# A Mamba block with a mixture of experts: from all experts to the two chosen, and one scan a step

## The chip, the cores and the metric

The kernel runs on one core of a Trainium2 chip. The metric is the device time of one execution in microseconds (us). The core has five engines that work side by side and meet through semaphores: PE (TensorE, matrix products and transposes into PSUM), DVE (VectorE), ACT (ScalarE), POOL (GpSimd, which has no access to PSUM) and SP (SyncE, which issues most transfers). Each engine takes its own instructions in order. SBUF is the working memory, and PSUM holds eight banks of 128 x 512 fp32.

## The reference, cut to what matters

The input x is (4, 128, 16, 16): 4 images, 128 channels, 256 positions, so 1024 tokens of 128 channels.

```python
def mamba(x, ...):                       # 16 sequences (4 images x 4 chunks of 32 channels), 256 positions
    xi, z = split(x @ in_proj)           # 64 channels each
    xc = silu(conv4(xi) + conv_b)
    dt, Bs, Cs = split(xc @ x_proj)      # 2, 16, 16
    dt = softplus(dt @ dt_proj + dt_proj_b)
    def step(h, (dt_t, B_t, C_t, x_t)):  # over the 256 positions; h: 64 channels x 16 states
        h = exp(dt_t * A) * h + (dt_t * x_t) * B_t
        return h, sum over the states of h * C_t
    y = (ys + xc * D) * silu(z)
    return y @ out_proj

x = x + proj(layer_norm(mamba(layer_norm(ln(x))) + skip))
t = tokens(x); n = layer_norm(t)
logits = n @ router                      # 16 experts
weights = softmax of the top two logits; all the others 0
for e in 16 experts:
    out += weights[:, e] * ((silu(n @ gate[e]) * (n @ up[e])) @ down[e])   # 128 -> 256 -> 128
return t + out
```

All in fp32. The reference runs every token through every expert and weighs 14 of 16 results with zero.

## The kernel before, in words

**Layout.** Channels lie on the 128 partitions and tokens along the free axis, in two halves of 512 tokens (`N`), which are two images each. Two chunks of 64 inner channels share the partitions, so the Mamba block has 4 groups (`GROUPS`: two halves times two pairs of chunks), each 128 x 512.

**Front.** Two layer norms, the input projections, a convolution of four taps on DVE and the softplus, of which DVE evaluates a polynomial (`softplus(gr, i)`, six operations for each group). Beside it the gate and up weights are loaded in 16 chunks of 256 KB and split into a rounded part and a rest (`W_hi`, `W_lo`, type fp32r): ACT and DVE round (lines 363 and 609), POOL subtracts (line 266).

**Scan.** 64 steps (`STEPS`), one for each of 16 states of each group. In step k PE spreads the state's row of B and of C over all partitions (`spread_b`, `spread_c`, into PSUM), ACT copies B to SBUF (`copy_b`) and computes the decay exp(dt A) into SBUF (`decay`), POOL multiplies u = dtx times B (`scan_input`), and DVE runs the recurrence along the positions (`scan`, line 650: two instructions of 256 columns, one for each image), weighs the state with C (`weigh`) and PE adds it up in PSUM with an identity product (`sum_state`). In odd steps up to step 49 DVE makes u itself (`on_dve`, line 638). From step 48 on the states are added by POOL (`add_state`). In the first `WARM_STEPS` = 8 steps PE does two idle products (`keep_warm`) in each.

**Back.** `back(hb, i)` is a list of 13 items for each half: output projection, skip, two layer norms, projection, residual, router, top two, weights. For half 0 its items are spread over steps 33 to 47 (`BACK_PE`, `BACK_ACT`, `BACK_DVE`: offset in steps to item), for half 1 over expert slots 15 to 27. Steps 50 to 63 run inside the first 14 expert slots (`beside`).

**Experts.** 64 slots: 2 halves x 16 experts x 2 halves of the hidden width. All 512 tokens of the half go through each expert. The tokens are scaled by the expert's weight before the up product (`scale_tokens`). Gate and up are each three fp32r products (hi x hi, hi x lo, lo x hi: `product`), down is one fp32 product in half 0 and three fp32r products in half 1. ACT takes tanh for the silu, DVE multiplies twice (`gate`, `hidden`), ACT and POOL split tokens and hidden values. The order on each engine is written out by hand; the waits are on semaphores, each counted up by one kind of instruction.

Of the kernel before, what the change touches and what calls it, by code (L numbers as in the profile page):

```python
# [6 lines left out]
P = 128  # L16
# [27 lines left out]
LAST_RESTS = 4
WARM_STEPS = 8

BACK_PE = {1: 1, 2: 2, 3: 3, 6: 5, 7: 6, 8: 7, 11: 9, 13: 11}
BACK_ACT = {3: 3, 4: 4, 8: 7, 9: 8, 11: 9, 12: 10, 14: 12}
BACK_DVE = {0: 0, 1: 1, 2: 2, 5: 4, 6: 5, 7: 6, 10: 8, 11: 9, 12: 10, 14: 12}
LATE = (3, 7, 11)  # L50
ITEMS = 13

F32, F32R, U32 = mybir.dt.float32, mybir.dt.float32r, mybir.dt.uint32
ALU, ACT = mybir.AluOpType, mybir.ActivationFunctionType

# [11 lines left out]
def build(nc, x, params, gate_w, up_w, down_w, out):  # L67
    with ExitStack() as ctx:
# [5 lines left out]
        STATE_SUM = (7, 6, 6)  # L74
        BACK = ((4, 5), (2, 3))
        YSUM, SPREAD = 6, 7
        GATE, UP = (4, 0), (5, 1)

        def b_bank(k):
            return (2, 1)[k % 2] if k < LEAD_END else 2  # L80

        def c_bank(k):
            return (3, 0)[k % 2] if k < LEAD_END else 3

        def on_dve(k):
            return k < LEAD_END and k % 2 == 1

        def copies(k):
            return sum(1 for j in range(k) if not on_dve(j))
# [10 lines left out]
        W_hi = [sb("Wg_hi", [P, E, F], F32R), sb("Wu_hi", [P, E, F], F32R)]  # L100
        W_lo = [sb("Wg_lo", [P, E, F], F32R), sb("Wu_lo", [P, E, F], F32R)]
        Wd = sb("Wd", [P, E, FH, C])
# [3 lines left out]
        ident = sb("ident", [P, P])  # L106
        iota_e = sb("iota_e", [P, BLK, E])
        sel = sb("sel", [P, NS, P], F32R)
        sel_e = sb("sel_e", [P // 2, E], F32R)
# [8 lines left out]
        y = sb("y", [P, GROUPS, N])  # L118

        top = sb("top", [P, BLK, 8])  # L120
        topi = sb("topi", [P, BLK, 8], U32)
        topf = sb("topf", [P, BLK, 2])
        w01 = sb("w01", [P, BLK, 2])
        e1 = sb("e1", [P, BLK, 1])
        cpad = sb("cpad", [P, BLK, P // 2])
        CE = sb("CE", [P // 2, HALVES, N], F32R)

        tn_hi = sb("tn_hi", [P, HALVES, N], F32R)
        tn_lo = sb("tn_lo", [P, HALVES, N], F32R)
        xs_hi = sb("xs_hi", [P, 2, N], F32R)  # L130
        xs_lo = sb("xs_lo", [P, 2, N], F32R)

        with ExitStack() as scan_ctx:
            def scan_sb(name, shape, dt=F32):
                return scan_ctx.enter_context(nc.sbuf_tensor(name, shape, dt))
            ring = scan_sb("ring", [P, 3 + 3 + 3 + 3 + 3, N])
            dtx = scan_sb("dtx", [P, GROUPS, N])

            BC = scan_sb("BC", [P, GROUPS, N], F32R)
        u, Bs, h, hc, dA = (ring[:, 3 * i:3 * i + 3] for i in range(5))  # L140
        Wd_hi = sb("Wd_hi", [P, E, FH, C], F32R)
        Wd_lo = sb("Wd_lo", [P, E, FH, C], F32R)
        hid_hi = sb("hid_hi", [P, 3, N], F32R)
        hid_lo = sb("hid_lo", [P, 3, N], F32R)

        xs = xc[:, 0, :]
        th = dt[:, 0:FH]
        hid = (y[:, 0:FH], zs[:, 0:FH])
# [3 lines left out]

        L = [chk[:, hb, 0:BLK * E].rearrange("p (b e) -> p b e", e=E) for hb in range(HALVES)]
        oh = [chk[:, hb, BLK * E:3 * BLK * E].rearrange("p (j b e) -> p j b e", j=2, e=E) for hb in range(HALVES)]
        tn = xm
        dtr = ring[0:DTK, 5:5 + GROUPS]
        lr = y
        lw = dtx

        stages = [ring[:, 9 + i] for i in range(4)] + [b[:, hb] for b in (sq, xm) for hb in range(HALVES)]  # L160

        def stage(c):
            return stages[c % STAGES].rearrange("p (e f) -> p e f", f=F)

        def weight_chunk(c):
            return c * WCH // E, slice(c * WCH % E, c * WCH % E + WCH)

        eps_in, eps, zero, mln2, rest_row = (cst[:, i:i + 1] for i in range(5))

        def p(name):  # L170
# [3 lines left out]

        names = ("uv_r x_in0 x_in1 par_in wd_in const0 const1 ident_r sel0 sel1 sel_r sele_r A_r cen_r sq_r mean_r var_r ln_r "
                 "rstd_r norm_r chk_r xi_r z_r tap0_r conv_r xc_r zs_r bc_r dtraw_r dtr_r dtp_r bch_r bcl_r abs_r lz_r lw_r "
                 "lq_r lp_r dt_r dtx_r pB pC Bs_r dA_r u_r scan_r hc_r red_r acc_r yg_r y_r op_r y2_r y3_r "
                 "pj_r x1_r tn_r tnh_r tnl_r lg_r L_r top_r topi_r topf_r dif_r ex_r sum_r w0_r w1_r eq_r ow_r ce_r "
                 "tr_r ceh_r cel_r ceb_r xs_r xsh_r xsl_r g_r up_r th_r m_r hid_r yd_r res_r out_d "
                 "w_hi w_hi2 w_lo wd_hi wd_lo hidh_r hidl_r rest0").split() + [f"w_in{c}" for c in range(CHUNKS_W)]
        S = {n: ctx.enter_context(nc.semaphore(n)) for n in names}


        def acc_count(k):
            return sum(1 for i in range(POOL0, k) if i % NS)

        step_at = {t * SCAN_SLOTS // (STEPS - LEAD_END): LEAD_END + t for t in range(STEPS - LEAD_END)}
        step_at[SCAN_SLOTS] = STEPS

        def beside(slot):
            return step_at.get(slot)

        def down_in_parts(slot):  # L200
            return FH * E <= slot < FH * (HALVES * E - 1)

        def down_chunk(slot):
            i = slot - SCAN_SLOTS - 3
            return i if i in range(E // 2) else None

        def back_item(slot):
            i = slot - SCAN_SLOTS - 1
            return i if i in range(ITEMS) and slot < FH * E else None
# [3 lines left out]
        @block.sync  # L213
        def _(sp):
            for hb in range(HALVES):
                sp.dma_start(X[:, hb, :].rearrange("p (b t) -> p b t", t=T),
                             x[2 * hb:2 * hb + 2].rearrange("b c t -> c b t")).then_inc(S[f"x_in{hb}"], 16)
            for c in range(CHUNKS_W):
                if c >= STAGES:
                    sp.wait_ge(S["w_lo"], c - STAGES + 1)  # L220
                elif c >= STAGES - HALVES:
                    sp.wait_ge(S["chk_r"], c - (STAGES - HALVES) + 1)
                elif c >= STAGES - 2 * HALVES:
                    sp.wait_ge(S["norm_r"], c - (STAGES - 2 * HALVES) + 1)
                w, es = weight_chunk(c)
                sp.dma_start(stage(c), (gate_w, up_w)[w][es].rearrange("e h f -> h e f"))\
                    .then_inc(S[f"w_in{c}"], 16)
                if c == STAGES - 1:
                    sp.dma_start(Wd[:], down_w.rearrange("e (f p) h -> p e f h", p=P)).then_inc(S["wd_in"], 16)
            for hb in range(HALVES):  # L230
                sp.wait_ge(S["res_r"], hb + 1)
                sp.dma_start(out[2 * hb:2 * hb + 2].rearrange("b c t -> c b t"),
                             X[:, hb, :].rearrange("p (b t) -> p b t", t=T)).then_inc(S["out_d"], 16)
            sp.wait_ge(S["out_d"], 16 * HALVES)

        @block.gpsimd
        def _(pool):
# [14 lines left out]
            for q in range(4):  # L252
# [5 lines left out]
            g.memset(cpad[:], 0.0).then_inc(S["const1"], 1)  # L258
            g.iota(iota_e[:], pattern=[[0, BLK], [1, E]], base=0, channel_multiplier=0,
                   allow_small_or_imprecise_dtypes=True).then_inc(S["const1"], 1)  # L260
# [4 lines left out]

            def split_rest(c):
                if c < ACT_ROUNDS:
                    pool.wait_ge(S["w_hi"], c + 1)
                else:
                    pool.wait_ge(S["w_hi2"], c - ACT_ROUNDS + 1)  # L270
                w, es = weight_chunk(c)
                g.tensor_tensor(W_lo[w][:, es], stage(c), W_hi[w][:, es].bitcast(F32), ALU.subtract)\
                    .then_inc(S["w_lo"], 1)

            for c in range(CHUNKS_W - LAST_RESTS):
                split_rest(c)
# [5 lines left out]
            def scan_input(k):  # L282
                if on_dve(k):
                    return
                pool.wait_ge(S["Bs_r"], copies(k) + 1)
                if k >= 3:
                    pool.wait_ge(S["scan_r"], 2 * (k - 2))
                g.tensor_tensor(u[:, k % 3], dtx[:, k // NS, :], Bs[:, copies(k) % 3], ALU.mult)\  # L288
                    .then_inc(S["u_r"], 1)

            def add_state(k):
                if k > POOL0:
                    pool.wait_ge(S["hc_r"], k + 1)
                    pool.wait_ge(S["acc_r"], acc_count(k))
                    g.tensor_tensor(y[:, k // NS, :], y[:, k // NS, :], hc[:, k % 3], ALU.add).then_inc(S["acc_r"], 1)  # L295

            def split_scaled(k):
                pool.wait_ge(S["xsh_r"], k + 1)
                if k >= 2:
                    pool.wait_ge(S["up_r"], FH * (k - 1))  # L300
# [757 lines left out]
```

## Time and profile before

| | |
|---|---|
| median of 3 runs | 392.16 us (391.69 to 392.66) |
| the profiled execution's own time | 393.7 us |
| its span, first to last instruction | 391.9 us |
| instructions | 3634 |
| PE busy | 341.5 us (87%) |
| DVE busy | 335.0 us (85%) |
| ACT busy | 196.7 us (50%) |
| POOL busy | 199.7 us (51%) |
| mean granted clock of PE | 0.869 |

The granted clock is given as a share of 2.4 GHz; PE has two levels, 1.00 and 0.50 (1.2 GHz), and other values are means over a stretch. A matmul's row in the timeline runs to its modelled end, so rows overlap and the distance between the starts of two rows tells more than their lengths; an fp32 product shows as two rows, an fp32r product or a transpose as one. An idle time in brackets stands before the instruction that ended it, with what released it.

### The profile page before, as it was taken

To read this page: it belongs to the slowest core of one execution; us is meant where nothing else is said; L and a number is where in the kernel's file an instruction comes from. 1 tells how busy PE (TensorE), PEld (TensorE's weight loads), DVE (VectorE), ACT (ScalarE), POOL (GpSimd) and SP (SyncE) were. 2 spreads that over 40 slices of the span, in tenths; PEclk is the share of its full clock that TensorE was granted. 3 is DMA by queue.
4 is the path that set the end of the run, shared out by engine and by line. 5 is a ranking of instruction groups with operands and counts; after the bars stand their busy time and mean duration, and the time that the engine had idled before them with its cause. 6 is when DMAs were issued, how large, how long until landed. Compare 5 with 4: busy or idle time off the path is not lost. (4 is left out here: it accounts for less than half of the span.)

```text
span 391.9 us, 3634 instructions
## 1 busy us (share of the span) xinstructions
PE 341.5 (87%) x986; PEld 174.5 (45%) x986; DVE 335.0 (85%) x518; ACT 196.7 (50%) x303; POOL 199.7 (51%) x167
## 2 busy tenths in 40 slices
PE   8693889997779878888879796799998999999996
PEld 5420544432222222234334333355565667777774
DVE  2699999779999999998999999997769687666774
ACT  3974622243433544463754445226793455666661
POOL 4447661224222331321467777754552277888882
PEclk9986555568865999985999989899999999999999
DMA  6592000000000000000000000000000000000000
GB/s 200 185 274 77 2 1 1 0 0 1 0 3 0 0 0 0 1 2 0 0 0 2 0 0 2 0 0 1 2 0 1 1 28 0 1 2 0 0 3 27
DMA packets 6644, 7.95 MB, mean 20 GB/s; under 512 B 352, under 2 KB 5472, under 8 KB 6624
## 3 DMA queue, kind: packets, MB, share of 16 engines
q1 hardware_dynamic: 6480, 7.34, 6.1%
q10 hardware_dynamic: 144, 0.38, 0.2%
q8 instruction: 8, 0.13, 0.1%
q14 instruction: 12, 0.10, 0.1%
HBM read 7.20 MB, written 0.52 MB: 20 GB/s over the span
## 5 line engine op out<-in xcount | busy, mean ns | idle before, releaser
L650 DVE TENSOR_TENSOR_SCAN ring<-ring 128x256 f32<-128x256 f32 x128 | 108.5, 887 | 0.0
L288 POOL TENSOR_TENSOR ring<-dtx,ring 128x512 f32<-128x512 f32 x39 | 56.4, 1447 | 99.0 <-ACT ring L441 66.1
L808 PE MATMUL bank<-BC,sel 64*128 64x512 f32 x128 | 56.5, 603 | 32.3 <-DVE ring L661 22.9
L447 ACT ACTIVATE ring<-dt,cst,A 128x512 f32<-128x512 f32 x64 | 51.3, 809 | 53.2 <-DVE ring L650 53.1
L512 ACT ACTIVATE dt<-bank,cst 128x512 f32<-128x512 f32 x64 | 43.9, 687 | 58.1 <-PE bank L808 58.1
L808 PE MATMUL bank<-ring,ident 128*128 128x512 f32 x96 | 71.4, 834 | 0.3 <-DVE y L670 0.2
L808 PEld LDWEIGHTS bank<-BC,sel 64*128 64x128 f32 x128 | 21.2, 220 | 103.9 <-DVE ring L661 56.1
L748 DVE SCALAR_TENSOR_TENSOR dt<-dt,bank 128x512 f32<-128x512 f32 x64 | 43.8, 684 | 26.4 <-ACT dt L512 26.4
L301 POOL TENSOR_TENSOR xs_lo<-xc,xs_hi 128x512 fp32r<-128x512 f32 x32 | 43.7, 1364 | 28.0 <-ACT xs_hi L499 28.0
L661 DVE TENSOR_TENSOR ring<-ring,bank 128x512 f32<-128x512 f32 x63 | 41.8, 663 | 3.8 <-PE bank L808 3.8
L441 ACT ACTIVATE ring<-bank 128x512 f32<-128x512 f32 x39 | 22.9, 587 | 28.7 <-PE bank L808 28.6
L938 PE MATMUL bank<-tn_hi,Wg_hi 128*128 128x512 f32 x64 | 32.1, 502 | 0.0
L938 PE MATMUL bank<-xs_hi,Wu_hi 128*128 128x512 f32 x64 | 27.8, 434 | 0.0
L295 POOL TENSOR_TENSOR y<-y,ring 128x512 f32<-128x512 f32 x15 | 19.3, 1287 | 14.9 <-DVE ring L661 14.9
L499 ACT ACTIVATE xs_hi<-xc 128x512 fp32r<-128x512 f32 x32 | 20.0, 625 | 13.1 <-DVE xc L744 13.1
L808 PE MATMUL bank<-xs_hi,Wu_lo 128*128 128x512 f32 x64 | 25.8, 404 | 0.0
L939 PE MATMUL bank<-xs_lo,Wu_hi 128*128 128x512 f32 x64 | 25.6, 399 | 0.0
L939 PE MATMUL bank<-tn_lo,Wg_hi 128*128 128x512 f32 x64 | 25.4, 397 | 0.0
L808 PE MATMUL bank<-tn_hi,Wg_lo 128*128 128x512 f32 x64 | 25.4, 397 | 0.0
L808 PEld LDWEIGHTS bank<-ring,ident 128*128 128x128 f32 x96 | 18.1, 236 | 15.9 <-issue 13.5
L333 POOL TENSOR_TENSOR hid_lo<-y,hid_hi 128x512 fp32r<-128x512 f32 x16 | 20.7, 1294 | 8.8 <-ACT hid_hi L506 8.8
L762 DVE TENSOR_TENSOR zs<-dt,bank 128x512 f32<-128x512 f32 x32 | 21.8, 682 | 2.8 <-DVE dt L748 0.4
(134 smaller groups left out, 563.3 us busy)
## 6 DMA issues: line engine op xcount, KB each, us to landing
ring<-gate_w SPq DMA_DIRECT2D x4, 256.0 KB, 5.0
ring<-up_w SPq DMA_DIRECT2D x4, 256.0 KB, 5.3
X<-x SPq DMA_DIRECT2D x2, 256.0 KB, 4.3
sq<-gate_w SPq DMA_DIRECT2D x2, 256.0 KB, 2.6
xm<-gate_w SPq DMA_DIRECT2D x2, 256.0 KB, 3.5
sq<-up_w SPq DMA_DIRECT2D x2, 256.0 KB, 3.0
xm<-up_w SPq DMA_DIRECT2D x2, 256.0 KB, 2.7
out<-X SPq DMA_DIRECT2D x2, 256.0 KB, 2.1
```

The source lines that it names most:

```text
L288: g.tensor_tensor(u[:, k % 3], dtx[:, k // NS, :], Bs[:, copies(k) % 3], ALU.mult)\
L301: g.tensor_tensor(xs_lo[:, k % 2, :], xs, xs_hi[:, k % 2, :].bitcast(F32), ALU.subtract)\
L441: a.activation(Bs[:, copies(k) % 3], bank[b_bank(k)][:], ACT.Copy).then_inc(S["Bs_r"], 1)
L447: a.activation(dA[:, k % 3], dt[:, k // NS, :], ACT.Exp, scale=A[:, s:s + 1], bias=zero)\
L512: a.activation(th[:, f, :], bank[GATE[f]][:], ACT.Tanh, scale=0.5, bias=zero).then_inc(S["th_r"], 1)
L650: v.tensor_tensor_scan(h[:, k % 3, t], dA[:, k % 3, t], u[:, k % 3, t], 0.0, ALU.mult, ALU.add).then_inc(S["scan_r"], 1)
L661: v.tensor_tensor(dst, h[:, k % 3], bank[c_bank(k)][:], ALU.mult).then_inc(S["hc_r"], 1)
L748: v.scalar_tensor_tensor(th[:, f, :], th[:, f, :], 1.0, bank[GATE[f]][:], ALU.add, ALU.mult)\
L762: v.tensor_tensor(hid[k % 2][:, f, :], th[:, f, :], bank[UP[f]][:], ALU.mult).then_inc(S["hid_r"], 1)
L808: return t.matmul(o, w, r, start=start, stop=stop).then_inc(S[name], 1)
L938: t.matmul(bank[b][:], w_hi, hi, start=first, stop=False)
L939: t.matmul(bank[b][:], w_hi, lo, start=False, stop=False)
```

## The change

**Scan.** The decay goes from SBUF to PSUM: two banks (`DECAY`), written by ACT, with the first column of each image set to zero once, so that one `tensor_tensor_scan` over 512 columns restarts at the second image by itself. POOL makes u in all 64 steps and no longer adds states; PE adds up all of them. B has one PSUM bank, and C one or two by step (`c_bank`). All 64 steps come before the experts. In PE's loop `spread_c(k + 1)` stands after `back`.

**Weights.** There are no hi/lo parts: gate and up lie side by side in one tensor (`Wgu`, 512 columns for each expert), loaded in two transfers, and down in one. All their products are fp32.

**Experts.** For each half, `place_rows` computes on DVE for each token and each of its two experts a row number in a table that is sorted by expert, where each expert's rows begin at a multiple of 128. The counts come from products with a triangle and with ones (`back` item 11). At most 23 tiles of 128 rows are needed for 1024 rows (`TILES`), and `owner` holds the expert of each tile. PE turns the normalised tokens to rows (`tok`), POOL scatters them to a DRAM table by eight indirect transfers (`send`), SP loads the table in four pieces. Then 46 tiles run: PE turns a tile (`turn`), reads its expert's number into a register (`value_load`), multiplies with that expert's slice of `Wgu` at a dynamic address (`gate_up`), turns the hidden values (`turn_hidden`) and multiplies them with the slice of `Wd` (`down`); ACT copies and takes tanh, DVE multiplies twice. The rows go to a second DRAM table, POOL gathers them by eight indirect transfers for each half (`fetch`), DVE weighs and adds the two rows of a token (`combine`), and PE turns the sums back. `back(1)` runs item by item in tiles 0 to 11. For half 0 the placing stands at step 48 and the eight scatters at steps 49 to 56.

```diff
-            def scan(k):
-                ...
-                for b in range(2):
-                    t = slice(b * T, (b + 1) * T)
-                    v.tensor_tensor_scan(h[:, k % 3, t], dA[:, k % 3, t], u[:, k % 3, t], 0.0,
-                                         ALU.mult, ALU.add).then_inc(S["scan_r"], 1)
+                v.tensor_tensor_scan(h[:, k % 3], bank[DECAY[k % 2]][:], u[:, k % 3], 0.0, ALU.mult, ALU.add)\
+                    .then_inc(S["scan_r"], 1)
...
+        def c_bank(k):
+            return 3 if k < NS // 2 or PAIRS * NS <= k < (PAIRS + 1) * NS + 2 else (3, 4)[k % 2]
...
+            for k in range(STEPS):            # PE
+                if k + 3 < STEPS:
+                    spread_b(k + 3, 2 if k < WARM_STEPS else 0)
+                if k >= 2:
+                    sum_state(k - 2)
+                back(0, BACK_PE.get(k - BACK_STEP))
+                if k + 1 < STEPS:
+                    spread_c(k + 1)
...
+            def send(hb, c):                  # POOL
+                ...
+                g.indirect_dma_start(out=rows_in[hb], out_offset=bass.IndirectOffsetOnAxis(ap=place[:, hb, c:c + 1], axis=0),
+                                     in_=tok[:, hb, b * P:(b + 1) * P], in_offset=None).then_inc(S[f"sent{hb}"], 16)
+            def fetch(hb, c):
+                if c == 0:
+                    pool.wait_ge(S[f"rows_out{hb}"], 16 * len(STORES))
+                    ...
+                g.indirect_dma_start(out=got[:, c, :], out_offset=None, in_=rows_out[hb],
+                                     in_offset=bass.IndirectOffsetOnAxis(ap=place[:, hb, c:c + 1], axis=0))\
+                    .then_inc(S[f"back{hb}"], 16)
...
+            def gate_up(n):                   # PE
+                ...
+                e = t.value_load(owner[0:1, hb, i:i + 1], min_val=0, max_val=E - 1)
+                pe.wait_ge(S["xt_r"], n + 1)
+                if n >= 2:
+                    pe.wait_ge(S["hid_r"], n - 1)
+                mm(bank[GATE_UP[n % 2]][:], xt[:, n % 2, :], Wgu[:, bass.ds(e * (2 * F), 2 * F)], "g_r")
...
+            for n in range(MOE_SLOTS + 3):
+                if n + 1 < MOE_SLOTS:
+                    turn(n + 1)
+                back(1, back_item(n))
+                if n < MOE_SLOTS:
+                    owners[n] = gate_up(n)
+                if n - 2 in range(MOE_SLOTS):
+                    turn_hidden(n - 2)
+                if n - 3 in range(MOE_SLOTS):
+                    down(n - 3, owners[n - 3])
...
+            for n in range(MOE_SLOTS + 3):    # ACT
+                if n + 1 < MOE_SLOTS:
+                    copy_turned(n + 1)
+                back(1, back_item(n))
+                if n < MOE_SLOTS:
+                    gate_tanh(n)
+                if n - 2 in range(MOE_SLOTS):
+                    copy_hidden(n - 2)
+                if n - 3 in range(MOE_SLOTS):
+                    copy_row(n - 3)
```

## Rows read from the trace of the kernel before

**Rows 1.** Stretches of the span: us, busy time (and count) by engine, PEclk, DMA share, GB/s.

```profile
48.30:84.40 36.10, 34.09 (x64) 15.18 (x63) 31.10 (x45) 9.50 (x14) 12.24 (x9) 0.50 0.00 0
84.40:141.80 57.40, 48.39 (x93) 14.89 (x92) 57.37 (x89) 25.31 (x35) 18.47 (x14) 0.79 0.00 1
...
200.20:257.00 56.80, 44.59 (x123) 22.08 (x122) 56.80 (x69) 24.34 (x37) 43.58 (x30) 0.91 0.00 1
257.00:388.60 131.60, 129.63 (x479) 85.62 (x477) 96.25 (x164) 76.32 (x125) 81.52 (x64) 1.00 0.01 3
```

The engines in these rows come in the order PE, PEld, DVE, ACT, POOL.

**Rows 2.** Groups by line and form: busy us, mean ns, idle before and releasers.

```profile
L650 DVE TENSOR_TENSOR_SCAN ring<-ring 128x256 f32<-128x256 f32 x128 | 108.5, 887 | 0.0
...
L447 ACT ACTIVATE ring<-dt,cst,A 128x512 f32<-128x512 f32 x64 | 51.3, 809 | 53.2 <-DVE ring L650 53.1
...
L661 DVE TENSOR_TENSOR ring<-ring,bank 128x512 f32<-128x512 f32 x63 | 41.8, 663 | 3.8 <-PE bank L808 3.8
...
L441 ACT ACTIVATE ring<-bank 128x512 f32<-128x512 f32 x39 | 22.9, 587 | 28.7 <-PE bank L808 28.6
...
L733 DVE TENSOR_TENSOR cpad<-chk 128x64 f32<-128x64 f32 x4 | 0.7, 221 | 0.1
```

**Rows 3.** Timeline, DVE and POOL in the scan: start us, us, instruction.

```profile
54.26 3.33 POOL L272 TENSOR_TENSOR Wu_lo<-xm,Wu_hi 128x512 fp32r<-128x512 f32 x2
54.78 3.37 DVE L650 TENSOR_TENSOR_SCAN ring<-ring 128x256 f32<-128x256 f32 x2
...
100.48 1.27 POOL L288 TENSOR_TENSOR ring<-dtx,ring 128x512 f32<-128x512 f32 x1 [4.24 <-DVE ring L650]
...
102.23 1.26 DVE L650 TENSOR_TENSOR_SCAN ring<-ring 128x256 f32<-128x256 f32 x2
103.41 0.66 DVE L661 TENSOR_TENSOR ring<-ring,bank 128x512 f32<-128x512 f32 x1
...
103.99 0.68 DVE L600 SCALAR_TENSOR_TENSOR y<-y,dt 128x512 f32<-128x512 f32 x1
```

**Rows 4.** Timeline of PE in the scan: B and C are spread by these products.

```profile
77.17 0.79 PE L808 MATMUL bank<-BC,sel 64*128 64x512 f32 x1
...
81.77 0.79 PE L808 MATMUL bank<-BC,sel 64*128 64x512 f32 x2
...
84.47 0.50 PE L808 MATMUL bank<-BC,sel 64*128 64x512 f32 x2
...
85.95 0.50 PE L808 MATMUL bank<-BC,sel 64*128 64x512 f32 x2
```

**Rows 5.** Timeline of the front, up to the first scan.

```profile
29.67 1.33 ACT L388 ACTIVATE dt<-dt,cst 128x512 f32<-128x512 f32 x2
...
33.87 1.75 DVE L587 TENSOR_TENSOR dtx<-dt 128x512 f32<-128x512 f32 x1
...
39.28 2.04 PE L808 MATMUL bank<-ring,par 5*128 5x512 f32 x2 [6.63 <-DVE BC L582]
...
40.50 0.69 DVE L604 SCALAR_TENSOR_TENSOR dt<-bank,y 128x512 f32<-128x512 f32 x1
...
48.31 2.77 DVE L650 TENSOR_TENSOR_SCAN ring<-ring 128x256 f32<-128x256 f32 x2
```

**Rows 6.** Timeline of PE, idle, expert stage and front; the transposes from the chain.

```profile
263.46 1.02 PE L808 MATMUL bank<-zs,Wd 128*128 128x512 f32 x2
264.41 1.08 PE L902 MATMUL bank<-y,par 128*64 128x512 f32 x4
...
298.55 0.63 PE bank L927 x4
...
9.90 2.84 PE L819 MATMUL bank<-mean_w 128*128 128x128 f32 x24
```

**Rows 7.** DMA issues (KB each, median us to landing) and the last instruction of the timeline.

```profile
out<-X SPq DMA_DIRECT2D x2, 256.0 KB, 2.1
...
388.63 0.69 DVE L753 TENSOR_TENSOR X<-X,bank 128x512 f32<-128x512 f32 x1 [1.57 <-PE bank L808]
```

More of the change, by code:

```diff
@@ L264, in _ @@
                             pattern=[[-1, P]], channel_multiplier=1).then_inc(S["ident_r"], 1)
[L266 to L276, printed above, removed]
+            g.memset(blank[:], 0.0).then_inc(S["blank_r"], 1)
+            g.memset(choice[:], 0.0).then_inc(S["one_r"], 1)
+            g.memset(ones[:], 1.0).then_inc(S["one_r"], 1)
+            pool.wait_ge(S["one_r"], 2)
+            g.affine_select(out=earlier[:], in_=ones[:], compare_op=ALU.is_gt, fill=0.0, base=0,
+                            pattern=[[1, P]], channel_multiplier=-1).then_inc(S["one_r"], 1)
             def scan_source(gr):
@@ L764, in _ @@
-            input_on_dve(1)
-            for k in range(SCAN0, SCAN1):
+                    v.tensor_tensor(w01[:, hb, 1, :], e1v, w01[:, hb, 0, :], ALU.mult).then_inc(S["w1_r"], 1)
+                if i == 11:
+                    place_rows(hb)
+            for k in range(STEPS):
                 scan(k)
@@ L774, in _ @@
                     finish_group(0)
[L775 to L798 removed]
+                if k == (PAIRS + 1) * NS + 3:
+                    finish_group(PAIRS)
@@ L799, in _, with result @@
+            def result(hb):
+                dve.wait_ge(S["sum_p"], hb + 1)
+                v.tensor_tensor(X[:, hb, :], X[:, hb, :], bank[BACK_TURN][:], ALU.add).then_inc(S["res_r"], 1)
+            for n in range(MOE_SLOTS):
+                back(1, back_item(n))
+                gate(n)
+                hidden(n)
+                if n == MOE_SLOTS - 4:
+                    combine(0)
+                if n == MOE_SLOTS - 2:
                     result(0)
+            combine(1)
             result(1)
@@ new lines, in back @@
+                    for d in range(1, BLK):
+                        t.matmul(rank, ones[:], choice[:, hb, (BLK - 1 - d) * E:(2 * BLK - 1 - d) * E], start=False,
+                                 stop=d == BLK - 1)
+                    for b in range(BLK):
+                        o = t.matmul(bank[bk[0]][:, 128:128 + E], ones[:], chosen[hb][:, b * E:(b + 1) * E],
+                                     start=b == 0, stop=b == BLK - 1)
+                    o.then_inc(S["rank_r"], 1)
+            for k in range(3):
+                spread_b(k)
@@ new lines, in sum_tokens @@
+            def sum_tokens(hb):
+                if hb:
+                    pe.wait_ge(S["res_r"], hb)
+                for b in range(BLK):
+                    pe.wait_ge(S["got_r"], BLK * hb + b + 1)
+                    o = t.transpose(bank[BACK_TURN][:, b * P:(b + 1) * P], got[:, b, :], ident[:])
+                o.then_inc(S["sum_p"], 1)
+            for name in ("wg_in", "wu_in", "wd_in"):
+                pe.wait_ge(S[name], 16)
+            pe.wait_ge(S["scan_r"], STEPS)
+            pe.wait_ge(S["Bs_r"], STEPS)
@@ L1015 @@
+            sum_tokens(1)
 def kernel(**inputs):
```

692 lines of the change are left out of this document (280 added, 412 removed).

## The prediction

> **What bounds the kernel now.** I read the busy times by stage first [rows 1]. In the scan (48.3 to about 257 us) DVE is the full engine: 57.37 of 57.4 us from 84.4 to 141.8, and 56.80 of 56.8 from 200.2 to 257, where scan steps and the first expert slots share it. In the last 131.6 us PE is busy for 129.63 at granted clock 1.00: the dense expert products bound that stage. Only 48.3 to 84.4 is bound otherwise: PE 34.09 of 36.10 at clock 0.50. Then the groups by line: the 256-column scans are the costliest, 128 of 887 ns [rows 2]. The timeline says why the mean is so high: a pair of scans takes 1.26 us alone, and 3.37 beside a 3.33 us GpSimd subtraction on two SBUF tensors; the weighing behind it, with one operand in PSUM, keeps 0.66 [rows 2, 3].
>
> **Front.** In the chain to the first scan the softplus of group 0 is released on ACT at about 30.4 (first half of a row that starts at 29.67), but DVE does weight roundings until 33.87, its square then takes 1.75 us, and dt is ready at 41.2 [rows 5]. Without roundings DVE starts at 30.4; the chain is one square, one tensor_scalar, four products, one BC rest, one maximum, eight operations of 0.6 to 0.7: dt at about 35.5. PE's idle 6.63 us before its last dt projection [rows 5] shrink to about 1. B now has one bank, so its first three copies go in single file (about 1.2 us more), then table load and decay as before: first scan at 41.6, not 48.31, so -6.7. The 6 MB of weights now go in at once and are needed only by the experts.
>
> **Steps 0 to 9: 36.1 us, as before.** While two idle products keep PE warm in each step, a step takes PE 4.60 us at half clock (77.17 to 81.77, [rows 4]). The same instructions stand in the new loop, so I carry over the stretch 48.30 to 84.40 whole. Below, the same work at full clock would be about 2.5 us a step (-11); above, nothing is added.
>
> **Steps 10 to 31.** Per step DVE does one 512 scan and one weighing; its own products into u, one every other step, go. A pair of 256 scans starts 1.18 before what follows, a weighing 0.58 [rows 3]. A single 512 scan is bounded by one wide tensor_tensor (0.58) and by the pair (1.26); nearest is the pair, with one fixed part less: 1.15. With 0.02 for reading PSUM, 1.75 a step. PE's step at full clock is 1.48 (84.47 to 85.95, [rows 4]), POOL's u 1.27 [rows 3], ACT's copy and decay 0.59 + 0.81 = 1.40 [rows 2]: all beneath 1.75, so DVE sets it. 22 x 1.75 = 38.5, plus 8 softplus operations x 0.6 and finish_group(0) 1.3: 44.6 (before: 57.4).
>
> **Steps 32 to 63.** 32 x 1.75 = 56.0. On DVE also: two finish_groups 2.6, seven wide operations of back(0) 4.6, some 35 narrow ones (routing and place_rows) x 0.18, by the 0.22 of a 64-wide one [rows 2], 6.3. New waits: in steps 32 to 49 C has a single bank, so PE may fill it for step k+1 only when step k is weighed, and PE's item of back(0) stands ahead of that in its queue. PE enters the iteration only when DVE is already at the item that waits for it: 1.48 for spreads and state sum, 0.95 for the item's matmul [rows 6], 0.2 to land: 2.6 of DVE idle, at six places (items 1, 2, 5, 6, 9, 11): 15.6. Behind the waiting DVE stand the next scan and, through it, decay and u. Last, eight scatters on POOL between its u. No row has an indirect DMA; the nearest lower row is no cost, the upper one the 2.1 us in which a store lands [rows 7]. I take 1.27, POOL's own instruction over 128 partitions. POOL then needs 2.54 a step instead of 1.75 for eight steps: 6.3. Stage: 90.8 plus about 1 for a stretch at half clock: 91.7. Scan over at 41.6 + 36.1 + 44.6 + 91.7 = 214.0.
>
> **Experts.** 46 tiles. PE per tile: three transposes of 0.16 (four in 0.63), gate and up in one fp32 matmul of 512 columns, 0.95 (263.46 to 264.41), and two of 128 columns at 2.84/12 = 0.24 [rows 6]: 1.9. ACT: three narrow copies and a tanh, each below the 0.59 of a 512-wide copy [rows 2]; DVE: two half-width operations below 0.66. Buffers are two to three deep and each engine's queue lags by a tile or more, so PE sets the pace. The register load of the expert's number has no row: below, nothing (PE's earlier products hide it); above, 2.1 us, the shortest landing of a transfer [rows 7], all of it exposed. I take 0.2 exposed, near the lower end, since the load stands behind a transpose and beside products that take 0.9 more: 2.1 a tile, 96.6 in all. The first twelve tiles carry back(1), a chain through PE, DVE and ACT: each item adds a 0.95 product to PE and waits for about two wide operations of 0.66: 2.4 each (0.95 if all the waits were hidden, 4.7 if it were waited for twice), 28.8. Half 1's rows must be scattered by tile 23: place_rows ends near tile 12, eight scatters and two landings take 15 us, eleven tiles 23: hidden; with scatters of 2.1 it is just hidden. Three drain iterations 1.6. Experts end at 341.0. They replace the expert work that before shared 200.2 to 257 and filled 257 to 388.6 [rows 1].
>
> **Tail.** Before, 3.3 us: add, store. Now: row copy 0.4, store 2.1, eight gathers x 1.27 = 10.2, landing 2.1, eight narrow DVE operations 1.9, transposes 0.3, the add 0.69, store 2.1 [rows 7], hand-overs 0.4: 20.2. Nothing runs beside it. With gathers of 0.4 it is 13, with 2.1 it is 27.
>
> The Trainium skill (DMA: Bandwidth & Descriptors, § Anatomy of one DMA — SWDGE (gpsimd) path) gives such a transfer a fixed 2.0 us or so, most of it the wait for the write's receipt. If that were paid by each scatter and gather in turn, the estimate would be 12 us longer; if the receipts overlap, the sum above stands. No row before has such a transfer.
>
> **Sum.** 41.6 + 36.1 + 44.6 + 91.7 + 127.0 + 20.2 = 361.2 of span, against 391.9; the profiled execution took 393.7, 1.8 more, and the median of the runs shown is 392.16, 1.5 less than that. So 361.2 + 1.8 - 1.5: **361 us**.
>
> **Rivals.**
> A, the forecast, about 361 (own range 343 to 382).
> B, the stalls don't come: PE is at full clock by the first steps (-11), back(0) hides (-12) and half of back(1) too (-14): 324. For it: PE's idle 6.63 us ahead of the scan shrink. Against: 36.1 us of dense PE work at 0.50 didn't lift the clock [rows 1, 4].
> C, slower: the expert stage runs at half clock. A tile of three transposes and three small fp32 products then costs PE twice 1.9, near 3.7: +71, 432. The 30.7 us saved are gone from 2.77 us a tile on. For it: back(1)'s waits open gaps on PE, and stretches with gaps had mean clocks of 0.79 to 0.91 [rows 1]. Against: 257 to 388.6 stayed at 1.00.
> The Trainium skill (TensorE: Matmul & The Clock Gate, § Part 4: PE-mode transpose) says the full clock doesn't come with transposes; a tile with three would be C's case. Four transposes among products ran at 0.16 each at 298.55, full speed [rows 6].
> D, slower too: the register load stands bare in each tile. At 1.2 us exposed a tile is 3.1: +46, 407; it decides from 0.87 exposed.
> E, the change doesn't do what it says for the scans: they still stretch beside GpSimd though decay is in PSUM. The mean pair now is 1.77 against 1.26 [rows 2, 3]: 64 x 0.5 = +32, 393.
>
> **Chances.** A 0.55, B 0.18, C 0.09, D 0.10, E 0.08. Faster by over 0.3% (about what a measurement here can tell from no change): A, B and the mild ends of D and E, 0.78; within it 0.04; slower 0.18. Eight in ten lie between 322 and 408: this leaves out C, the low end of B and the far end of D.
>
> **What would show it.** First scan near 41.6; its rows 1.15 and never longer beside POOL; scan starts 4.6 apart until step 8, then 1.75; DVE idle before back(0)'s items, released by PE; tiles 2.1 apart, PE the releaser; POOL issues 1.27 apart; 20 us from the last product to the end. The prediction fails if tiles take over 2.8, or if scans show lengths that follow POOL.

## The result, and the profile after

The changed kernel takes 362.44 us (median of 10 runs, 357.98 to 369.47), the kernel before 392.22; the ratio is 0.921 with an interval of 0.916 to 0.927. Ratios and the medians below leave disturbed executions out; without them the changed kernel's median is 360.8. The profiled execution took 360.7 us, its span is 358.8.

The forecast was 361 us. Stage by stage the sum holds less well than in total:

| stage | forecast, us | measured, us | difference |
|---|---|---|---|
| front, to the first scan | 41.6 | 42.8 | +1.2 |
| steps 0 to 9 | 36.1 | 26.2 | -9.9 |
| steps 10 to 31 | 44.6 | 49.7 | +5.1 |
| steps 32 to 63 | 91.7 | 100.5 | +8.8 |
| experts | 127.0 | 119.9 | -7.1 |
| tail | 20.2 | 19.7 | -0.5 |
| span | 361.2 | 358.8 | -2.4 |

The stretches of the changed kernel, with the columns of [rows 1] (us, then busy time and count of PE, weight loads, DVE, ACT, POOL, then granted clock, DMA share, GB/s):

```profile
0.00:42.80 42.80, 33.98 (x105) 16.21 (x106) 22.54 (x36) 28.63 (x44) 11.10 (x32) 0.84 0.78 239
42.80:69.00 26.20, 24.34 (x74) 11.39 (x73) 23.23 (x29) 13.10 (x21) 14.03 (x11) 0.87 0.00 1
69.00:118.70 49.70, 43.33 (x88) 13.29 (x88) 49.35 (x55) 29.06 (x45) 30.70 (x25) 0.76 0.00 0
118.70:186.30 67.60, 46.88 (x110) 18.47 (x110) 41.82 (x77) 26.70 (x43) 20.39 (x17) 0.75 0.00 0
186.30:219.30 33.00, 28.73 (x56) 9.05 (x57) 27.91 (x34) 17.75 (x26) 26.23 (x22) 0.74 0.21 62
219.30:258.40 39.10, 30.50 (x133) 17.03 (x131) 18.01 (x54) 21.50 (x53) 0.00 (x0) 0.96 0.00 1
258.40:339.10 80.70, 70.33 (x335) 44.59 (x334) 34.45 (x91) 40.88 (x142) 15.34 (x16) 0.94 0.23 68
339.10:358.80 19.70, 1.17 (x4) 0.73 (x4) 2.61 (x9) 0.28 (x1) 7.57 (x8) 0.52 0.20 63
```

Look for a full engine in each row. From 69 to 118.7 it is DVE (49.35 of 49.7). From 118.7 to 186.3 (steps 32 to 48) none is: DVE has 41.82 of 67.6, so 25.8 us go to waits; that is the largest loss in the new kernel. In the last row almost nothing works. The scan stage ends at 219.3 instead of about 257 [rows 1]; from there to the end the changed kernel takes 139.5 us and the kernel before 134.9, so the time was won up to the end of the scan and not behind it. (The kernel before did its first expert slots beside the scan.)

The groups that answer to those of [rows 2], from the page (busy us, mean ns of one, idle before):

```profile
L266 POOL TENSOR_TENSOR u<-dtx,Bs 128x512 f32<-128x512 f32 x64 | 83.1, 1301 | 74.4 <-ACT Bs L390 61.1
...
L565 DVE TENSOR_TENSOR_SCAN h<-bank,u 128x512 f32<-128x512 f32 x64 | 77.9, 1217 | 14.3 <-ACT bank L397 12.1
...
L573 DVE TENSOR_TENSOR hc<-h,bank 128x512 f32<-128x512 f32 x64 | 42.2, 661 | 3.8 <-PE bank L723 3.8
...
L282 POOL DMA_INDIRECT got<-rows_out,place x16 | 15.2, 949 | 65.1 <-DMA rows_out<-rows 60.8
L274 POOL DMA_INDIRECT rows_in<-tok,place x16 | 16.5, 1029 | 57.2 <-DVE place L608 53.9
```

64 scans of 1217 ns replace 128 of 887, and they no longer stretch: the shortest took 1206 ns, the longest 1225. That is 30.6 us of DVE saved (108.5 less 77.9).

### The profile page after: what moved, and what is told of

It reads as the page before. It is cut to its first block, busy times and chain, and to the rows that moved or that the text cites. A ratio compares the mean times of both kernels' runs of the same rounds, so it can differ in the third digit from the quotient of the medians.

```text
span 358.8 us, 3648 instructions
## 1 busy us (share of the span) xinstructions
PE 279.2 (78%) x898; PEld 130.8 (36%) x898; DVE 219.9 (61%) x380; ACT 177.9 (50%) x372; POOL 125.4 (35%) x128
## 3 DMA queue, kind: packets, MB, share of 16 engines
q0 software_dynamic: 1024, 2.10, 1.9%
## 4 chain that ended last, share of the span: by engine, by line
PE 28%; issue 10%; POOL 5%; ACT 4%; another core or an unknown queue 4%; DVE 3%; DMA 1%; POOLq 0%; ACTq 0%
PE bank L723 19%; PE bank L895 4%; PE bank L885 2%; POOL rows_in L274 2%; POOL got L282 2%; POOL u L266 1%; PE bank L867 1%; ACT hidt L458 1%; ACT L419 1%; DMA got<-rows_out,place 1%; ACT xt L445 1%; ACT sq L317 1%; PE bank L824 1%; PE bank L904 0%
## 5 line engine op out<-in xcount | busy, mean ns | idle before, releaser
L266 POOL TENSOR_TENSOR u<-dtx,Bs 128x512 f32<-128x512 f32 x64 | 83.1, 1301 | 74.4 <-ACT Bs L390 61.1
L723 PE MATMUL bank<-hc,ident 128*128 128x512 f32 x128 | 90.5, 798 | 0.0
L565 DVE TENSOR_TENSOR_SCAN h<-bank,u 128x512 f32<-128x512 f32 x64 | 77.9, 1217 | 14.3 <-ACT bank L397 12.1
L723 PE MATMUL bank<-BC,sel 64*128 64x512 f32 x128 | 45.2, 615 | 35.7 <-DVE hc L573 33.1
L390 ACT ACTIVATE Bs<-bank 128x512 f32<-128x512 f32 x64 | 38.2, 596 | 66.7 <-PE bank L723 66.2
L723 PE MATMUL bank<-Wgu,xt 128*128 x92 | 52.8, 657 | 2.7 <-issue 2.0
L397 ACT ACTIVATE bank<-dt,cst,A 128x510 f32<-128x510 f32 x64 | 49.5, 776 | 9.7 <-DVE h L565 9.7
L573 DVE TENSOR_TENSOR hc<-h,bank 128x512 f32<-128x512 f32 x64 | 42.2, 661 | 3.8 <-PE bank L723 3.8
L895 PE MATMUL bank<-Wd,hidt 128*128 x184 | 30.0, 288 | 3.5 <-issue 2.8
L723 PEld LDWEIGHTS bank<-hc,ident 128*128 128x128 f32 x128 | 23.8, 231 | 20.5 <-issue 18.6
L895 PEld LDWEIGHTS bank<-Wd,hidt 128*128 128x128 f32 x184 | 25.5, 200 | 4.6 <-issue 4.4
```

The costliest lines, as they stand in the source:

```text
L266: g.tensor_tensor(u[:, k % 3], dtx[:, k // NS, :], Bs[:, k % 3], ALU.mult).then_inc(S["u_r"], 1)
L390: a.activation(Bs[:, k % 3], bank[B_BANK][:], ACT.Copy).then_inc(S["Bs_r"], 1)
L397: a.activation(inner[0], inner[1], ACT.Exp, scale=A[:, s:s + 1], bias=zero).then_inc(S["dA_r"], 1)
L565: v.tensor_tensor_scan(h[:, k % 3], bank[DECAY[k % 2]][:], u[:, k % 3], 0.0, ALU.mult, ALU.add)\
L573: v.tensor_tensor(hc[:, k % 3], h[:, k % 3], bank[c_bank(k)][:], ALU.mult).then_inc(S["hc_r"], 1)
L723: return t.matmul(o, w, r, start=start, stop=stop).then_inc(S[name], 1)
```

## The experiments

Eleven kernels ran. Each edit is against the changed kernel, unless it says otherwise.

**1. The same kernel again.**

> The changed kernel once more, nothing edited. Theory: everything that was read from its first profile is fixed by the program: first scan at about 42.8 us, scan starts about 2.5 us apart in steps 5 to 9 and 3.1 in steps 13 to 17, the last scan at 217 to 218, two pauses of 5 to 7 us in the expert stage (about 266 to 273 and 299 to 307), 12.5 us from the last product to the first sum of the tail; ratio to the kernel before 0.92. Rival: what depends on the granted clock or on transfers moves; then the pauses fall elsewhere or are missing, and the early steps may be 4.6 apart, which costs up to 10 us.

Measured: 360.7 us. The first scan came at 43.0, the last at 217.8, and both pauses of the expert stage stood where they were (about 268 to 273 and 302 to 306). Steps 0 to 9 took the same time:

```profile
43.00:69.20 26.20, 24.37 (x74) 11.41 (x73) 23.25 (x29) 13.10 (x21) 14.01 (x11) 0.87 0.00 1
```

So what was read from the first profile came again. The rival, early steps 4.6 us apart, did not show here, but it did in other profiles; experiment 4 comes back to it.

**2. The softplus with one operand in PSUM.** The forecast gave these operations 0.6 us. In the changed kernel's timeline (start, us, instruction) one takes 1.49:

```profile
78.79 1.27 POOL L266 TENSOR_TENSOR u<-dtx,Bs 128x512 f32<-128x512 f32 x1 [1.58 <-DVE h L565]
79.12 1.49 DVE L534 SCALAR_TENSOR_TENSOR y<-y,dtx 128x512 f32<-128x512 f32 x1
...
80.53 1.21 DVE L565 TENSOR_TENSOR_SCAN h<-bank,u 128x512 f32<-128x512 f32 x1
```

GpSimd's u ends at 80.06, and DVE's operation 0.55 after it: it looks like a wait of 0.94 inside the instruction.

```diff
+            def poly(gr):
+                return bank[5][:] if gr == 3 else lr[:, gr, :]
...
+                q = poly(gr)
...
-                    v.scalar_tensor_tensor(lr[:, gr, :], lr[:, gr, :], 0.0 if i == 1 else LOG1P[4 - i], lw[:, gr, :],
+                    v.scalar_tensor_tensor(q, q, 0.0 if i == 1 else LOG1P[4 - i], lw[:, gr, :],
...
```

> Softplus polynomial of group 3 (steps 12 to 17) is built up in an idle PSUM bank instead of SBUF; group 2 (steps 6 to 11) stays as it is. Theory: the 1.34 to 1.49 us of those operations are DVE waiting for GpSimd's u, because all their operands lie in SBUF; with one operand in PSUM the first four of group 3 fall to about 0.7 and steps 12 to 16 come 2.35 us apart instead of 3.1; group 2 keeps about 1.4. Total 3 to 4 us less than the changed kernel, if PE's clock follows. Rival 1: the operations are long for another reason (their place behind the weighing, or the clock of PE): lengths stay at 1.4. Rival 2: lengths fall, but PE or ACT is late next and the last scan stays at 217 to 218.

Measured, the timeline of that kernel:

```profile
87.21 2.51 POOL L266 TENSOR_TENSOR u<-dtx,Bs 128x512 f32<-128x512 f32 x2
...
88.25 0.69 DVE L540 SCALAR_TENSOR_TENSOR bank<-bank,dtx 128x512 f32<-128x512 f32 x1
88.85 1.21 DVE L571 TENSOR_TENSOR_SCAN h<-bank,u 128x512 f32<-128x512 f32 x1
```

The operation starts inside GpSimd's u and takes 0.69; steps 12 to 16 are 2.31 apart. The theory was right on the lengths. The time, 359.9 us, gained only about 1, as steps 0 to 9 took 35.7 us here, 9.5 more than in the changed kernel's profile. For the same reason group 2 was no control: with PE at half clock the first of its steps were 4.6 apart, and where its operations met GpSimd's u (DVE from 81.18, u from 81.28), DVE had started first and kept its 0.68, and u took 1.71 instead of 1.27. A control is the kernel without gathers of half 0 (experiment 6), whose scan stage is unchanged and whose steps 0 to 9 took 35.9 us: there the operations of group 3 beside u still took up to 1.47 (one of them below), and steps 10 to 31 took 47.3 us, against 44.3 with the bank. So the edit is worth about 3 us, as forecast.

```profile
91.43 1.46 DVE L531 SCALAR_TENSOR_TENSOR y<-y,dtx 128x512 f32<-128x512 f32 x1
```

**3. The decay back in SBUF: one part undone.**

```diff
...
-                v.tensor_tensor_scan(h[:, k % 3], bank[DECAY[k % 2]][:], u[:, k % 3], 0.0, ALU.mult, ALU.add)\
+                v.tensor_tensor_scan(h[:, k % 3], dA[:, k % 2], u[:, k % 3], 0.0, ALU.mult, ALU.add)\
...
```

> One part undone: ACT writes the decay to SBUF, as in the kernel before, and the one 512-column scan reads both operands from there; u stays with GpSimd. Theory (the price that the prediction gave to its case E): scan and u then exclude each other, a step without other work becomes 1.2 + 1.27, about 2.4 us instead of 1.71, scans show lengths of 1.22 to 2.5, and the time is 20 to 32 us more than the changed kernel's. Rival: the lengths of the scans before came from having two of them or from GpSimd's subtractions, and one scan of 512 columns keeps 1.22 us with either source: no change beyond 3 us.

Measured: 390.0 us, 29 more than the changed kernel, ratio to the kernel before 1.007 (1.000 to 1.014). Its groups and its timeline:

```profile
L566 DVE TENSOR_TENSOR_SCAN h<-dA,u 128x512 f32<-128x512 f32 x64 | 101.7, 1589 | 14.0 <-issue 7.4 <-ACT dA L398 6.5
...
109.22 1.27 POOL L267 TENSOR_TENSOR u<-dtx,Bs 128x512 f32<-128x512 f32 x1 [1.23 <-DVE h L566]
...
109.58 2.00 DVE L566 TENSOR_TENSOR_SCAN h<-dA,u 128x512 f32<-128x512 f32 x1
```

The scan that starts beside u takes 2.00 instead of 1.22, and steps without other work are 2.50 apart instead of 1.71; a scan alone keeps 1.21, so it is not SBUF as such that costs. With the decay in SBUF the kernel is no faster than the one before. Not all of the 29 us is the operand's, though: in the profiles 22 of them lie between step 10 and the last scan, and 6 in steps 0 to 9 (32.1 us against 26.2), where the clock alone moves unedited steps by as much (experiment 4). So the PSUM operand is worth 22 to 29 us; case E had 32.

**4. Without the idle products.** In some profiles whose first steps were not edited, steps 0 to 9 took 35.9 us, in others 26.2: the same instructions, at another clock.

```diff
-                    spread_b(k + 3, 2 if k < WARM_STEPS else 0)
+                    spread_b(k + 3)
```

> The two idle products that PE does in each of the first eight steps are left out. Theory: at half clock they are what makes a step 4.6 us (2.7 without them), so steps 0 to 9 take about 26 us in every execution, whichever clock the chip grants, and the time is that of the best executions or lower; last scan at 215 to 219. Rival: with a PE that has gaps the clock stays at half for much longer, so steps 10 to 31 come 2.7 apart instead of 1.71: up to 20 us lost.

Measured: 354.1 us, ratio to the kernel before 0.900 (0.886 to 0.914), 6.6 less than the changed kernel. First two rows: steps 0 to 9 and 10 to 31 of this kernel; third, in a fence of its own: steps 0 to 9 of the kernel without gathers of half 0 (experiment 6), whose first steps are unchanged.

```profile
43.00:67.20 24.20, 16.30 (x38) 5.30 (x36) 24.20 (x30) 12.04 (x19) 12.78 (x10) 0.78 0.00 1
67.20:115.30 48.10, 40.64 (x92) 12.44 (x90) 48.06 (x56) 29.94 (x46) 31.33 (x25) 0.86 0.00 1
```
```profile
43.80:79.70 35.90, 33.47 (x68) 15.11 (x66) 24.82 (x30) 12.03 (x19) 12.40 (x10) 0.55 0.00 0
```

DVE is full (24.20 of 24.20) though the clock stood at 0.78. The rival did not come: in steps 10 to 31 the clock was 0.86, between the 0.76 of the changed kernel and the 0.90 of the kernel in the third row, and these steps took 48.1 us against 49.7 and 47.3. In the third row PE is the busy engine (33.47 of 35.90, DVE 24.82), so the products that were to keep the clock up made the steps PE's when it was down. No profile without them had a clock as low as 0.55 there, so what such steps would take is not shown. What decides between 26 and 36 us stays open: profiles with the same first steps showed 26.2 (three), 32.3 (two) and about 36 (three).

**5. Two banks for C in steps 32 to 49.** In the changed kernel DVE waits like this, with what PE did meanwhile:

```profile
131.51 0.66 DVE L573 TENSOR_TENSOR hc<-h,bank 128x512 f32<-128x512 f32 x1
136.76 0.69 DVE L483 TENSOR_TENSOR xm<-chk,bank 128x512 f32<-128x512 f32 x1 [4.60 <-PE bank L723]
...
132.22 0.79 PE L723 MATMUL bank<-BC,sel 64*128 64x512 f32 x2 [2.56 <-DVE hc L573]
132.95 2.07 PE L723 MATMUL bank<-hc,ident 128*128 128x512 f32 x2
134.81 1.91 PE L723 MATMUL bank<-chk,mean_w 128*128 128x512 f32 x2
```

PE starts only when step 35 is weighed (2.56 idle, released by `hc`), and then does the spreads, the state sum and the item's product one after the other, at half clock. That is the chain of the forecast, at 4.60 instead of 2.6. The edit gives half 0's back stage a bank that is free by then:

```diff
-        BACK = ((5, 4), (3, 4))
+        BACK = ((5, 6), (3, 4))
...
-            return 3 if k < NS // 2 or PAIRS * NS <= k < (PAIRS + 1) * NS + 2 else (3, 4)[k % 2]
+            return 3 if k < NS // 2 else (3, 4)[k % 2]
...
```

> Half 0's back stage uses the PSUM bank of group 1's state sum (free by then) as its second bank, so that C keeps two banks in steps 32 to 49. Theory: with a single bank PE can only enter a step when the step before is weighed, and each item of the back stage stands bare in front of the waiting DVE; with two banks PE is one step ahead, the idle time of DVE in this stretch (about 25 us in some eight places) falls to under 10 and the last scan comes at about 203 instead of 217.5: ratio to the changed kernel about 0.96. Rival: the waits are the chain of the back stage itself (product, then DVE, then the next product, one item a step), and a second bank only moves them: under 5 us gained, DVE still idle 2 us or more in front of each item.

Measured: 336.8 us, ratio to the kernel before 0.866 (0.852 to 0.879). Steps 32 to 48 in this kernel, and the same stretch in combo3 (experiment 7), which has this edit too:

```profile
126.90:170.00 43.10, 39.43 (x114) 14.84 (x114) 42.08 (x78) 27.51 (x44) 21.18 (x17) 0.96 0.00 1
```
```profile
110.70:153.80 43.10, 39.77 (x114) 14.64 (x114) 42.05 (x78) 27.55 (x44) 21.18 (x17) 0.96 0.00 1
```

They took 43.1 us instead of 67.6, with DVE busy for 42.08: its idle time fell from 25.8 to 1.0, not merely under 10. Nearly the whole loss hung on the one bank; the theory was right and its 14.5 us too small. The clock was higher too, 0.96 against 0.75, with fewer gaps on PE.

**6. The expert stage: fixed slices, no gathers, paced gathers.** Undisturbed tiles are mostly 1.73 to 1.78 us apart; the forecast was 2.1. Twice the row of tiles breaks. PE's tiles, then ACT in the first break, both in the changed kernel (`<-remote` means that the profile names no engine as the releaser):

```profile
283.53 1.12 PE L723 MATMUL bank<-Wgu,xt 128*128 x2
...
285.31 1.12 PE L723 MATMUL bank<-Wgu,xt 128*128 x2
...
287.05 1.11 PE L723 MATMUL bank<-Wgu,xt 128*128 x2
...
268.57 0.28 ACT L462 ACTIVATE rows<-bank 128x128 f32<-128x128 f32 x1 [2.30 <-remote]
...
270.74 0.47 ACT L451 ACTIVATE th<-bank,cst 128x256 f32<-128x256 f32 x1 [1.73 <-remote]
...
272.93 0.38 ACT L458 ACTIVATE hidt<-bank 128x256 f32<-128x256 f32 x1 [1.71 <-remote]
```

ACT waits for products that PE's rows show as done: the copy at 268.57 waits, by the program, only for the signal of the down product, which started at 265.53 and was 0.6 us long. Either PE's signal came late or ACT took it up late; the trace doesn't tell which. Three tiles cost 6.6 us more than their 1.75 in the first break, 7.2 in the second. Both lie where GpSimd issues eight indirect transfers 1.25 us apart. First the register load is taken away (the kernel then leaves out that the slice follows the tile's owner):

```diff
-                e = t.value_load(owner[0:1, hb, i:i + 1], min_val=0, max_val=E - 1)
+                e = i * E // TILES
...
```

> Each tile takes a weight slice fixed in the program (23 tiles spread over the 16 experts), so no register is loaded; left out is that the slice follows the tile's owner. All gathers and scatters stay. Theory: the register load costs nothing in the undisturbed tiles (1.8 us apart, PE without a gap), but it is what makes PE's signals late while GpSimd issues indirect transfers; without it the pauses at about 266 to 273 and 299 to 307 go and the time falls by 8 to 12 us. Rival: the pauses belong to the indirect transfers alone; then they stay as they were, 5 to 7 us each, and the time falls by under 2 us. Should the tiles fall clearly below 1.8 us, the load was on the path after all.

Measured: 356.6 us. Its PE tiles and its ACT in the second break:

```profile
297.80 1.02 PE L723 MATMUL bank<-Wgu,xt 128*128 128x512 f32 x2
...
299.43 1.02 PE L723 MATMUL bank<-Wgu,xt 128*128 128x512 f32 x2
...
304.94 0.28 ACT L462 ACTIVATE rows<-bank 128x128 f32<-128x128 f32 x1 [1.45 <-remote]
306.34 0.28 ACT L445 ACTIVATE xt<-bank 128x128 f32<-128x128 f32 x1 [1.12 <-remote]
```

The theory was wrong: the breaks stay (5.4 and 5.7 us, counted in the same way). What the load costs shows in the tiles: 1.63 instead of 1.75, about 0.11 each, some 5 us over all of them; the time fell by 4. Next the gathers of half 0, `fetch(0, c)` with its weighing and sum, are left out:

> The eight gathers of half 0, their weighing and their sum are left out (half 0 is stored without its expert sum); all else stands. Theory: the pause of PE, ACT and DVE at 299 to 307 comes from the eight gathers that GpSimd issues beside the tiles; without them the tiles run on at 1.8 us apart there, the pause at 266 to 273 beside the scatters of half 1 stays, and the time is 5 to 7 us less, plus under 2 for the DVE and PE work left out. Rival: the pause belongs to the tiles (the register load of the expert's number, the loads and stores of rows): it stays at its place and the time falls by under 2 us.

Measured: 356.7 us. The second break was gone, the tiles from 295 to 310 stood 1.7 to 1.9 apart; the first break stayed. So the gathers, or the work that goes with them, make it. Last, all eight stay, but each waits for tiles:

```diff
+                if hb == 0:
+                    pool.wait_ge(S["row_r"], TILES + 2 + 3 * c // 2)
```

> The changed kernel, but each of the eight gathers of half 0 waits until one or two more tiles are done (27 us for the eight instead of 10); the scatters of half 1 stay in one row, as the control. Theory: the pause at 299 to 307 comes from indirect transfers that follow one another 1.25 us apart; paced, each leaves PE's signals alone and the pause goes: 5 to 6 us less, while the pause at 266 to 273 stays. Rival: each gather costs the tiles its own part (about 0.8 us), wherever it stands: the lost time is spread over the tiles from 295 on, and the time stays within 2 us of the changed kernel's.

Measured, in the profiled execution, whose scan stage ended as in experiment 1 (last scan at 217.8): span 351.0, 7.8 us less. The median of three, 356.8 us, is 4 less, but the ratio to the kernel before, 0.923 (0.914 to 0.932), can't be told from the changed kernel's; so the trace is the evidence. A gather and the tiles around it:

```profile
301.41 0.94 POOL L284 DMA_INDIRECT got<-rows_out,place  x1 [2.59 <-ACT rows L464]
...
300.77 1.08 PE L725 MATMUL bank<-Wgu,xt 128*128 x2
...
302.54 1.12 PE L725 MATMUL bank<-Wgu,xt 128*128 x2
```

The tiles run through at 1.77, and the scatters of half 1, in one row, broke theirs as before. So it is the dense sequence that costs, not each gather, and not the weighing and sum behind them, which still stand. Why ACT goes on late beside it is not settled.

**7. Put together.** Combo1: experiments 2 and 5, and the gathers in pairs with a signal for each block.

```diff
-                for c in range(TOP * BLK):
-                    fetch(hb, c)
+                for b in range(BLK):
+                    for j in range(TOP):
+                        fetch(hb, j * BLK + b)
```

> Three edits at once: C with two banks in steps 32 to 49, the polynomial of group 3 in PSUM, and the gathers issued by pairs (both rows of a block of 128 tokens one after the other) with a signal for each block, so that weighing and transposing of three blocks run beside the remaining gathers. Theory: the gains add: about 22 us, 3 us and 2 to 2.5 us in the tail (from the first gather to the end 15.0 instead of 17.0): 333 to 337 us. Rival: with the stalls gone another resource sets the pace of steps 12 to 17 and the gains overlap: 337 to 340.

Measured: 328.8 us, ratio to the kernel before 0.839 (0.827 to 0.850): better than forecast, and no run shows why. From the first gather to the end of the span the tail took 15.7 instead of 17.0.

> As combo1, and also the idle products of the first eight steps left out and the polynomial of group 2 built up in PSUM too (C keeps one bank until step 12 for it). Theory: about 6 us from the idle products and up to 0.75 for each of the five operations of group 2: 319 to 323 us. Rival: with one bank of C and no idle products PE's clock or the single bank sets steps 6 to 12, which stay 2.5 to 3 apart: 323 to 328.

Measured: 325.6 us (323.1 to 327.7), ratio 0.841 (0.834 to 0.849), from executions beside another set of runs of the kernel before. The time lies in the rival's range, 323 to 328, but the rival's mechanism did not come: steps 5 to 17 were 2.31 apart, as the theory has it, and steps 0 to 9 took 23 us. Combo1 had been faster than thought, the difference is about 3 us, and by the ratios the two can't be told apart.

Combo3 adds paced gathers and scatters, and this:

```diff
-                    owners[n] = gate_up(n)
+                    gate_up(n, owners[n])
+                    if n + 1 < MOE_SLOTS:
+                        owners[n + 1] = load_owner(n + 1)
```

> As combo2, and three edits in the expert stage: the gathers of half 0 wait for tiles as in the paced run, the scatters of half 1 go in pairs two tiles apart, and the register for the next tile's expert is loaded right behind this tile's gate and up product instead of just ahead of its own. Theory: both pauses go (about 6 and 5 us), and the load, which the run with fixed slices priced at 0.11 us a tile, hides behind a product of 0.95 us (tiles 1.64 instead of 1.75 us apart, 4 to 5 us): 308 to 312 us. Rivals: the scatters now end so late that the table of half 1 arrives after tile 22 is done, a wait of 2 to 6 us at that tile; the load costs its 0.11 us wherever it stands (tiles still 1.75): 313 to 320.

Measured: 311.7 us, ratio to the kernel before 0.793 (0.787 to 0.799). Its PE:

```profile
245.40 0.33 PE L876 MATMUL bank<-ident,rows 128*128 128x128 f32 x1 [3.85 <-DMA rows<-rows_in]
...
258.81 1.02 PE L733 MATMUL bank<-Wgu,xt 128*128 x2
...
260.44 1.02 PE L733 MATMUL bank<-Wgu,xt 128*128 x2
```

The tiles are 1.63 apart, so the load is hidden behind the product. ACT has no such late wait any more. But the first rival came too: the table of half 1 arrives late (3.85 idle, then a tile at half clock), which takes back most of what pacing the scatters gave.

## Why the prediction came out, and where its steps missed

The total stood 1 us from the forecast because errors of 1 to 10 us in both directions met; that it came so close is luck. By its steps:

- **Front** (right up to dt): dt was ready at 35.2 (forecast 35.5), PE's 6.63 us of idle time [rows 5] became 1.18. The way from dt to the first scan was the miss of 1.2: 7.6 us, where 41.6 leaves 6.1. The forecast's own terms, 7.1 as before [rows 5] and 1.2 for B's copies, add up to more than the 6.1 that it took.
- **Steps 0 to 9** (missed, 9.9 too long): "I carry over the stretch 48.30 to 84.40 whole." The instructions are the same, the clock was not: 0.87 instead of 0.50 [rows 1]. This execution came near the -11 named below it, the clock part of rival B, and three other profiles showed the 36.
- **Steps 10 to 31** (missed, 5.1 too short): a bare step is 1.71 us (forecast 1.75), with a scan of 1.22 that starts 1.14 ahead of the weighing (forecast 1.15). Its 0.02 for reading PSUM shows in no run: alone, a scan takes 1.21 from SBUF too (experiment 3). The term that failed is "8 softplus operations x 0.6": six of the eight took 1.34 to 1.49 (five with two SBUF tensors, and one `tensor_scalar` with a single one, which takes 0.40 alone), and the two that read a bank took 0.68 beside u. The forecast explained the stretch of two-SBUF operations for the scan and did not ask which other DVE operations would now meet GpSimd's u. The Trainium skill (SBUF — State Buffer, § Who interferes with whom) says that a DVE instruction with two inputs in SBUF and a GpSimd instruction that reads SBUF exclude each other, and one with a single SBUF input and no two-port mode is free; the traces agree: 1.49 against 0.69 for the softplus, 2.00 against 1.22 for the scan.
- **Steps 32 to 63** (mechanism right, size missed): six places at 2.6, 15.6 us in all. Measured: 25.8 of idle time in steps 32 to 48, of which the six places are 20.0. At full clock the size is right (2.66 at 129.71, 2.51 at 151.56); at half clock a place costs up to 4.60, and two weighings also waited 1.88 each behind PE's variance product. Experiment 5 shows that nearly all of it hangs on the one bank. (The terms listed for this stage add up to 91.4 before the last 1 us, not to the 90.8 written there.) GpSimd's pace with a scatter in each step was 2.49 us (forecast 2.54).
- **Experts** (missed, 7.1 too long, by errors that met): a tile was 1.75, not 2.1, 16 us less over 46, as the work itself took 1.63, not 1.9 (transposes start 0.11 apart, not 0.16; gate and up 0.86, not 0.95), and the register load exposed 0.11, not 0.2 (rival D far off); half 1's back stage added 16.0 us to the first twelve tiles (3.20 from start to start), not 28.8, nearer the low end of 0.95 each than the 2.4 taken; the two breaks, which no step foresaw, took 13.8 us; and filling and draining the row of tiles took 7.8 beyond the tiles themselves (4.0 from the last weighing to the first product, 5.5 from the last to the end, less one tile), not 1.6. Smaller delays of single tiles are the other 1.8. The scatters of half 1 were "hidden" only as far as the data's arrival goes: the first break lies beside them.
- **Tail** (right): issues 1.25 us apart (forecast 1.27), 10 us for eight:

```profile
341.77 0.95 POOL L282 DMA_INDIRECT got<-rows_out,place  x1 [37.05 <-DMA rows_out<-rows]
343.02 0.95 POOL L282 DMA_INDIRECT got<-rows_out,place  x1 [0.30 <-issue]
...
350.53 0.94 POOL L282 DMA_INDIRECT got<-rows_out,place  x1 [0.30 <-issue]
353.04 0.87 DVE L696 TENSOR_SCALAR got<-got,w 128x128 f32<-128x128 f32 x4 [16.98 <-DMA got<-rows_out,place]
```

The last gather lands 2.5 us after its issue. The Trainium skill (DMA: Bandwidth & Descriptors, § Anatomy of one DMA — SWDGE (gpsimd) path) puts some 2.0 us of such a transfer down as fixed; the 2.5 fits that. As the issues stand 1.25 apart, the fixed parts of the eight overlapped, so the sum stood.

- **Rival C** didn't come: in tiles 1.75 apart the clock stood at 1.00 for 18 us (280 to 298), with three transposes in each. The Trainium skill (TensorE: Matmul & The Clock Gate, § Part 4: PE-mode transpose) says that the full clock does not engage for transposes; in these tiles, where six passes of products stand beside them, it stayed, and the measurement decides. (By its own tile of 3.7 the rival's price would have been 74 us, not 71.)
- **Rival E** didn't come, and experiment 3 shows that its mechanism was real and its price of 32 somewhat high (22 to 29).

## What to carry to other kernels

When an operand moves to PSUM so that DVE and GpSimd stop excluding each other, list every other DVE operation that will run beside GpSimd, and move one operand of each too. Where an engine works ahead for another through a single buffer, an inserted item costs its whole chain: look for a bank that has become free before accepting the wait. A sum that comes out in total is checked stage by stage, since here four stages were off by 5 to 10 us each.

## What the runs showed of the hardware that was not expected

- Beside eight indirect transfers issued by GpSimd 1.25 us apart, ACT waited up to 3.0 us at a time for products that PE had done, from about the fifth transfer on; with the transfers in pairs spread over several tiles (combo3) no such wait showed. What delays ACT is open.
- A register load on PE ahead of a product exposed about 0.11 us; behind the previous gate and up product it exposed nothing (1.63 us a tile, as without a load).
- When DVE's operation on two SBUF tensors and GpSimd's u met, the one that started second took longer: DVE's 1.49 instead of 0.69, or u's 1.71 instead of 1.27.
- The same first steps ran in 26.2, 32.3 or about 36 us in different profiles, at mean granted clocks of 0.87, 0.68 and 0.55; without the idle products they took 24.2 at a mean clock of 0.78.
